# A transformer block with gating: packed loads split by head dimension, second-half sums moved from GpSimd to VectorE, projections reordered, and unread matrix products added

## What was changed

The packed load of a group becomes six transfers instead of four. The one of the keys, whose outermost dimension was 3 copies of 24 rows, becomes three transfers with the 24 rows outermost; those of the queries, which had 3 copies outermost, have the 8 dimensions outermost. Waits of SyncE between the first loads are taken out, and the third maxima's move goes ahead of the loads of sequence 1. The two sums of sequence 1 go from GpSimd to VectorE; ScalarE calls a square root on one element ahead of the gates' products, and the standard deviation of sequence 0 stands earlier among these products. On TensorE the queries are projected ahead of the keys, the transposes of sequence 1 stand ahead of the first lead products, the values of sequence 0 behind two of them, and unread products (`spin`: bfloat16, 512 columns, results never read) stand between the lead tiles: four more ahead of the transposes, nine among the lead tiles.

```diff
@@ -285,7 +285,6 @@
         x2_ready = sem("x2_ready")
         qk_mm, v_mm, qk_ready, parts_ready, v_ready = (
             sem("qk_mm"), sem("v_mm"), sem("qk_ready"), sem("parts_ready"), sem("v_ready"))
-        x2_pool = sem("x2_pool")
         rest_ready, act_made = sem("rest_ready"), sem("act_made")
         part_wr = sems("part_wr", 2)
         ld_ones, ld_qk, ld_max = sem("ld_ones"), sems("ld_qk", HG), sems("ld_max", 2)
@@ -448,14 +447,13 @@
                 heads = slice(4 * hg, 4 * hg + 4)
                 sp.wait_ge(part_wr[b], 16 * 2 * HG)
                 if b:
-                    sp.wait_ge(ld_qk[hg], 16 * 4 * b)
-                sp.dma_start(K9[0:KQ, b, heads, :].rearrange("r h t -> r (h t)"),
-                             k_d[b, :, :, hg].rearrange("i d g t -> (i d) (g t)").unsqueeze(0).to_broadcast(
-                                 [3, 3 * HD, 4 * SEQ])).then_inc(ld_qk[hg], 16)
+                    sp.wait_ge(ld_qk[hg], 16 * 6 * b)
                 for i in range(3):
+                    sp.dma_start(K9[24 * i:24 * i + 24, b, heads, :].rearrange("r h t -> r (h t)"),
+                                 k_d[b, :, :, hg].rearrange("i d g t -> d i (g t)")).then_inc(ld_qk[hg], 16)
                     sp.dma_start(Q9[24 * i:24 * i + 24, b, heads, :].rearrange("r h t -> r (h t)"),
-                                 q_d[b, i, :, hg].rearrange("d g t -> d (g t)").unsqueeze(0).to_broadcast(
-                                     [3, HD, 4 * SEQ])).then_inc(ld_qk[hg], 16)
+                                 q_d[b, i, :, hg].rearrange("d g t -> d (g t)").unsqueeze(1).to_broadcast(
+                                     [HD, 3, 4 * SEQ])).then_inc(ld_qk[hg], 16)
 
             def load_max(u):
 
@@ -470,23 +468,20 @@
             store_parts(0, k_d, kparts)
             sp.wait_ge(parts_ready, 2)
             store_parts(0, q_d, qparts)
-            sp.wait_ge(x2_ready, TB)
-            sp.wait_ge(x2_pool, 1)
+            sp.wait_ge(x2_ready, TB + 1)
             load_packed(0, 1)
             load_max(0)
             load_packed(0, 0)
-            sp.wait_ge(ld_qk[1], 16 * 4)
             load_packed(0, 2)
-            sp.wait_ge(ld_qk[0], 16 * 4)
             sp.wait_ge(parts_ready, 3)
             store_parts(1, k_d, kparts)
             sp.wait_ge(parts_ready, 4)
             store_parts(1, q_d, qparts)
             load_max(1)
             load_packed(0, 3)
+            load_max(2)
             load_packed(1, 0)
             load_packed(1, 1)
-            load_max(2)
             load_packed(1, 2)
             load_packed(1, 3)
             for u in range(3, UNITS):
@@ -587,13 +582,6 @@
                     g.indirect_dma_start(y0_d, bass.IndirectOffsetOnAxis(ap=slots0[:, i, D:W0].bitcast(U32), axis=0),
                                          yrow0[:, i, :], None, bounds_check=2 * N - 1, oob_is_err=False).then_inc(y0_wr, 16)
 
-            second = slice(TB, T)
-            pool.wait_ge(act_made, 1)
-            me.link(g.tensor_tensor(x1[:, second, :], got0[:, second, 0, :], x1[:, second, :], ALU.add))
-            pool.wait_ge(act_made, 2)
-            g.tensor_tensor(x2[:, second, :], got0[:, second, 1, :], x1[:, second, :], ALU.add).then_inc(x2_pool, 1)
-
-
             def first_rest_of(full, rest, parts, b, ready):
                 cols = slice(b * SEQ, (b + 1) * SEQ)
                 pool.wait_ge(qk_ready, ready)
@@ -790,7 +778,7 @@
             def evac_projection(b, n):
                 full, parts, vec, bk = ((kf, kparts, V_BSK, 3), (qf, qparts, V_BSQ, 2))[n]
                 cols = slice(b * SEQ, (b + 1) * SEQ)
-                act.wait_ge(qk_mm, 2 * b + n + 1)
+                act.wait_ge(qk_mm, 2 * b + (n if b else 1 - n) + 1)
                 s.activation(full[:, cols], bank(bk), ACT.Identity, bias=vcol[:, vec:vec + 1])
                 s.activation(parts[:, 0, cols], bank(bk), ACT.Identity, bias=vcol[:, vec:vec + 1]).then_inc(qk_ready, 1)
 
@@ -802,14 +790,20 @@
                 act.wait_ge(rest_ready, k)
                 s.copy(parts[:, 1, b * SEQ:(b + 1) * SEQ], rest).then_inc(act_made, 1)
 
+            def gated(k, t):
+                return s.activation(got0[:, t, k, :], got0[:, t, k, :], ACT.Copy, scale=gate[0][:, k, t:t + 1])
+
+            s.activation(tmp8[0:1, 0:1], ident[0:1, 0:1], ACT.Sqrt)
             act.wait_ge(vc_ready, 1)
-            for k in range(2):
-                for t in range(TB, T):
-                    if k == 0:
-                        act.wait_ge(ld_slots[t // 2], 32)
-                    ins = s.activation(got0[:, t, k, :], got0[:, t, k, :], ACT.Copy, scale=gate[0][:, k, t:t + 1])
-                ins.then_inc(act_made, 1)
+            for t in range(TB, T):
+                act.wait_ge(ld_slots[t // 2], 32)
+                ins = gated(0, t)
+            ins.then_inc(act_made, 1)
+            gated(1, TB)
             std_of(2, 2, [0])
+            for t in range(TB + 1, T):
+                ins = gated(1, t)
+            ins.then_inc(act_made, 1)
             evac_xT(2, V_LN1, [0])
             std_of(2, 2, [1])
             evac_projection(0, 0)
@@ -1314,11 +1308,17 @@
                                        in1=x1[:, t, :], op0=ALU.mult, op1=ALU.add).then_inc(x2_ready, 1)
             dve.wait_ge(x2_ready, TB)
             stats(x2, 2, 0, again=True)
+            second = slice(TB, T)
+            dve.wait_ge(act_made, 1)
+            me.step(v.tensor_tensor(x1[:, second, :], got0[:, second, 0, :], x1[:, second, :], ALU.add))
             scale_of(x2, xn, 2, 0, again=True)
-            dve.wait_ge(x2_pool, 1)
+            dve.wait_ge(act_made, 2)
+            me.wait()
+            v.tensor_tensor(x2[:, second, :], got0[:, second, 1, :], x1[:, second, :], ALU.add).then_inc(x2_ready, 1)
+            dve.wait_ge(x2_ready, TB + 1)
             stats(x2, 2, 1, again=True)
             scale_of(x2, xn, 2, 1, again=True)
-            dve.wait_ge(qk_mm, 2)
+            dve.wait_ge(qk_mm, 1)
             dve.wait_ge(vc_ready, 3)
             v.tensor_scalar(qmask[0], bank(2), hmask[:, 0, 0:1], hmask[:, 1, 0:1], ALU.mult, ALU.add).then_inc(vc_ready, 1)
 
@@ -1740,7 +1740,7 @@
                 u, r = n // MU, n % MU
                 t, b, h = r // 4, u // HG, 4 * (u % HG) + r % 4
                 if r == 0 or n == LEAD:
-                    pe.wait_ge(ld_qk[u % HG], 16 * 4 * (b + 1))
+                    pe.wait_ge(ld_qk[u % HG], 16 * 6 * (b + 1))
                 ring_free("row", n)
                 m.matmul(bank(ring_bank("row", n)), Q9[0:KQ, b, h, t * P:(t + 1) * P], K9[0:KQ, b, h, :],
                          start=True, stop=True).then_inc(s1_mm, 1)
@@ -1820,29 +1820,38 @@
                     ins = tp(ps[:, at, s * P:(s + 1) * P], oT[u % 2][:, s * P:(s + 1) * P], P)
                 ins.then_inc(o_tp, 1)
 
-            for i in range(64):
+            for i in range(68):
                 spin(512)
             transpose_tiles(xn, ln_out, 2 * T, ln_tp, [0])
             for i in range(4):
                 spin(512)
+            project_heads(0, 1)
             project_heads(0, 0)
-            project_heads(0, 1)
-            project_values(0)
+            transpose_tiles(xn, ln_out, 2 * T, ln_tp, [1])
+            pe.wait_ge(vc_ready, 4)
             pe.wait_ge(qk_ready, K_0)
-            pe.wait_ge(vc_ready, 4)
             lead_tiles(0)
             lead_tiles(1)
-            transpose_tiles(xn, ln_out, 2 * T, ln_tp, [1])
+            project_values(0)
             lead_tiles(2)
+            spin(512, 3)
             lead_tiles(3)
+            spin(512, 3)
             project_heads(1, 0)
             lead_tiles(4)
+            spin(512)
             lead_tiles(5)
+            spin(512)
             project_heads(1, 1)
             lead_tiles(6)
+            spin(512)
             lead_tiles(7)
+            spin(512)
             project_values(1)
             lead_tiles(8)
+            pe.wait_ge(qk_ready, K_1)
+            for i in range(3):
+                spin(512, 3)
             max_rows(0, 6)
             pe.wait_ge(qk_ready, V_1)
             def row_tiles(first, end):
@@ -1873,7 +1882,7 @@
                 elif st < TB * UNITS:
                     if st == DIRECT_STEPS:
                         pe.wait_ge(ld_ones, 16)
-                        pe.wait_ge(ld_qk[0], 16 * 4)
+                        pe.wait_ge(ld_qk[0], 16 * 6)
                     if st - 1 in BY_ROWS or st % TB == 0 and st not in BY_ROWS:
                         pe.wait_ge(ld_max[u % 2], 16 * (u // 2 + 1))
                     score_pair(2 * st)
```

## What the kernel has to compute

```python
x = x + tanh(g_xattn[0]) * L0_xattn(layernorm(x), ctx_1024, ...)
x = x + tanh(g_ffn[0])   * L0_ffn(layernorm(x), ...)      # 8 experts, top 2: out = sum_k gate_k * y[slot_k]
x = x + tanh(g_xattn[1]) * L1_xattn(layernorm(x), ctx_1024, ...)
x = x + tanh(g_ffn[1])   * L1_ffn(layernorm(x), ...)   # 24 experts, top 2

# in L1_xattn (x = x * 0.1 first):
nx = ln(x, g_ln1, b_ln1)
q, k, v = heads(nx @ W_sq + b_sq), heads(nx @ W_sk + b_sk), heads(nx @ W_sv + b_sv)
s  = einsum('bhqd,bhkd->bhqk', q, k) * SCALE
so = merge(einsum('bhqk,bhkd->bhqd', softmax(s), v)) @ W_so + b_so
# then cross-attention on ctx_1024 and a feed-forward of width 512
```

## The kernel as it stood

| what | value |
|---|---|
| median of 3 runs | 449.51 us (447.62 to 450.67) |
| profiled execution, its own time | 453.14 us, its span 451.2 us, mean granted TensorE clock 0.911 |
| busy: PE, DVE, ACT, POOL | 396.5, 260.8, 208.8, 115.8 us |
| granted clock, slices 12 to 14 of 40 (135 to 169 us) | 5, 5, 5 tenths |
| granted clock, slices 17 and 18 (192 to 214 us) | 7, 8 tenths |
| chain that ended last | PE 45%, DMA 13%, DVE 10%, ACT 7% |

### One profiled run, no edit

One profiled execution on the slowest core, in us unless ns is written; L12 is line 12 of the kernel. 1 busy time (PEld: TensorE's weight loads), 2 busy tenths in 40 slices (PEclk: granted clock), 3 DMA queues, 4 the chain that ended last, 5 costly groups with the idle time before them and its releaser, 6 DMA issues.

```text
span 451.2 us, 7132 instructions
## 1 busy us (share of the span) xinstructions
PE 396.5 (88%) x2708; PEld 219.4 (49%) x2714; DVE 260.8 (58%) x665; ACT 208.8 (46%) x337; POOL 115.8 (26%) x159
## 2 busy tenths in 40 slices
PE   8899898998989798979999879998799799989980
PEld 3676457963432222312333257664475443658780
DVE  4528942316664437847884278663637947676337
ACT  4224221204552235635778849665555436365310
POOL 3210478652550007200000000001000043563442
PEclk9999699999895559978999999999899999699996
DMA  6399314113223221200000000000599967532142
GB/s 112 110 183 326 120 50 125 42 41 102 48 74 107 74 77 78 80 31 2 3 2 3 0 1 0 2 0 1 206 383 291 268 202 250 180 94 84 25 108 58
DMA packets 33437, 44.45 MB, mean 99 GB/s; under 512 B 3874, under 2 KB 19242, under 8 KB 33404
## 3 DMA queue, kind: packets, MB, share of 16 engines
q1 hardware_dynamic: 30716, 36.99, 27.5%
q0 software_dynamic: 2688, 7.02, 5.5%
HBM read 31.67 MB, written 12.21 MB: 97 GB/s over the span
## 4 chain that ended last, share of the span: by engine, by line
PE 45%; DMA 13%; DVE 10%; ACT 7%; issue 4%; POOL 3%; SPq 2%; DVEq 0%; POOLq 0%; ACTq 0%
PE ps L1810 6%; PE ps L1529 6%; PE ps L1793 5%; PE ps L1745 5%; PE ps L2118 4%; DMA R<-R 4%; DMA R<-q_d 3%; PE ps L2147 2%; DMA R<-h_d,srow 2%; PE ps L1924 2%; PE ps L1757 2%; PE ps L1977 2%; PE ps L1698 2%; PE ps L1933 2%; PE ps L1684 2%
## 5 line engine op out<-in xcount | busy, mean ns | idle before, releaser
L1339 DVE TENSOR_REDUCE early<-ps 128x1 f32<-128x512 f32 x108 | 68.5, 684 | 32.9 <-PE ps L1745 32.6
L843 ACT ACTIVATE R<-ps 128x1024 f32<-128x1024 f32 x64 | 62.7, 1021 | 45.1 <-PE ps L1793 31.8
L1745 PE MATMUL ps<-R 72*128 72x512 bf16 x108 | 43.0, 453 | 4.2 <-DMA R<-q_d 4.0
L1793 PE MATMUL ps<-R 75*128 75x512 bf16 (+1 forms) x120 | 39.8, 425 | 3.9 <-DMA R<-R 3.8
L1529 PE MATMUL ps<-ident,R 128*77 128x128 f32 (+1 forms) x216 | 33.0, 287 | 7.5 <-DMA R<-disp_d 2.1
L1810 PE MATMUL ps<-R,vaug 128*9 128x512 f32 x256 | 38.6, 679 | 0.6 <-ACT R L843 0.6
L1529 PEld LDWEIGHTS ps<-ident,R 128*77 128x77 f32 (+1 forms) x216 | 24.8, 148 | 26.8 <-issue 9.9
L676 POOL DMA_INDIRECT R<-h_d,srow x16 | 16.3, 1019 | 71.4 <-DMA h_d<-ff 66.4
L1533 PE MATMUL ps<-early,ones_b 128*128 128x512 bf16 x95 | 26.6, 433 | 1.8 <-POOL ident L529 1.6
L1745 PEld LDWEIGHTS ps<-R 72*128 72x128 bf16 x108 | 10.6, 105 | 34.7 <-DVE early L1339 12.6
L617 POOL CAST mparts<-early 128x16 bf16<-128x16 f32 x8 | 1.6, 196 | 91.5 <-DVE early L1339 91.3
(11 more groups left out here) (353 smaller groups left out, 735.3 us busy)
## 6 DMA issues: line engine op xcount, KB each, us to landing
R<-in_L_ffn_W_dram SPq DMA_DIRECT2D x1, 6144.0 KB, 21.0
h_d<-R SPq DMA_DIRECT2D x12, 256.0 KB, 3.1
R<-k_d SPq DMA_DIRECT2D x8, 288.0 KB
R<-q_d SPq DMA_DIRECT2D x24, 96.0 KB
R<-in_L_ffn_w_dram SPq DMA_DIRECT2D x1, 2048.0 KB, 16.1
h_d<-ff SPq DMA_DIRECT2D x6, 256.0 KB, 3.4
disp_d<-R SPq DMA_DIRECT2D x1, 1032.0 KB, 12.1
R<-disp_d SPq DMA_DIRECT2D x4, 258.0 KB, 4.0
```

Of the source, the lines that this page charges most:

```text
L843: s.activation(probs[idx % 4], ps[:, 2 * (idx % 2):2 * (idx % 2) + 2, :].rearrange("p b t -> p (b t)"), ACT.Exp, scale=QK_SCALE).then_inc( ...
L1339: v.tensor_reduce(mcol[:, u, col:col + 1], bank(ring_bank("row", n)), AX.X, ALU.max).then_inc(s1_max, 1)
L1745: m.matmul(bank(ring_bank("row", n)), Q9[0:KQ, b, h, t * P:(t + 1) * P], K9[0:KQ, b, h, :], start=True, stop=True).then_inc(s1_mm, 1)
L1793: ins = m.matmul(bank(2 * (idx % 2) + j), K9[0:depth, b, h, kt * P:(kt + 1) * P], Q9[0:depth, b, h, :], start=True, stop=not by_rows)
```

## Expected

TensorE in program order was taken to bound the kernel, slowed by its granted clock and packed loads. Waits 6, half clock 10, later dip 2 and front 2 sum to 20 us off 449.5: 430 us, between 421 and 444.

## Measured

Faster: a run takes 4.8% less time than it did.

The changed kernel took 431.85 us (median of 4 runs, 427.07 to 437.42), the kernel before on the same chip 450.09 us; the ratio is 0.952, with a 95% interval of 0.942 to 0.962.

The account below looks back on a forecast made before the run.

Parts of the forecast that it names:

- loads that feed 3 of 16 engines: Packed loads run at a DMA share of about 0.2; with 24 or 8 rows outermost they should land several times sooner.
- The waits: TensorE's waits for query loads (4.0 us) and moved maxima (3.8 us): most of 7.8 us to go, say 6.
- The clock: Some 34 us of TensorE at half clock could shrink by some 15 us if the clock holds; 10 us counted.
- a later dip: TensorE's clock of 0.7 and 0.8 in slices 17 and 18 should go with its wait, worth 2 us.
- the low clock follows idle stretches that belong to packed loads: TensorE's clock of 0.50 from 140 to 165 us comes after idle time spent waiting for query loads and moved maxima.
- the unread products to help hold the clock: Unread products on TensorE may not hold its clock everywhere, so 10 us is counted instead of some 15.
- The front: Ahead of the lead tiles, the filled 1.77 us idle gap, earlier square-root table and earlier transposes: 2 us gained.
- The four unread products that were to fill the gap ahead of the transposes: TensorE idles 1.77 us before the first transposes; four more unread products fill that gap.
- They cost little, since lead tiles wait for VectorE: The nine unread products among the lead tiles cost little, since those tiles wait for VectorE's maxima.

## Review

### Why the prediction was right, and where its terms were off

**The main cause is the dimension that stands outermost in the packed loads.** With 3 copies outermost, the loads ran at 76 to 82 GB/s while the 16 DMA engines were busy for 0.19 to 0.20 of the time, as in this window of the kernel before (clock, DMA share and GB/s stand last); 3 of 16 would be 0.19:

```profile
175.00:180.00 5.00, 4.81 (x29) 1.61 (x31) 4.65 (x10) 3.16 (x4) 4.92 (x7) 1.00 0.19 79
```

With 8 or 24 outermost, and the number of transfers, bytes and everything else as before, the kernel took 433.9 us against 448.1 (ratio 0.966, interval 0.958 to 0.974), at up to 179 GB/s and a share of 0.58. Taking the form of the loads alone out of the change made it 463.7 us instead of 441.6, slower than the kernel before. The prediction of 430 us with its reason, loads that feed 3 of 16 engines, held: the changed kernel took 431.85 us, though on a second chip it took 441.64 us.

The Trainium skill, "DMA: Bandwidth & Descriptors", section "Rules for kernel authors", says that a small outermost dimension, such as a leading broadcast of c copies, confines a transfer to at most c engines. The trace agrees as far as it goes: a share of 0.19 is 3 of 16, and it rose to 0.58 with 8 and 24 outermost. It gives the mean over the engines, and not which of them worked.

**The waits.** The prediction counted 6 of 7.8 us of waits for query loads and moved maxima to go. All 7.8 us went in the changed kernel. How many go depends on the rest: with only the form of the loads changed to six transfers, one wait of 2.3 us was left, with four transfers and only the order of the rows changed 0.6 us, and with the change less its unread products 3.5 us in two waits. In the whole change TensorE comes to that point later, for it spends 2.2 us more in the lead tiles and then runs at a lower clock; that the loads are in time for this reason is argued, not shown. The waits that went did not all turn into time: in self-attention TensorE's idle time fell from 9.0 to 4.4 us, since 1.56 us of the waits stood just ahead of it, and waits for GpSimd grew from 1.3 to 2.5 us.

**The clock.** Counted: 10 us from half-clock work and 2 from a later dip. Between the first row tile and the last product with the values, TensorE was busy 114.0 us at a mean clock of 0.82 before, and 100.6 us at 0.93 in the first profiled execution of the changed kernel: 13.5 us. A second execution of it had 0.86 and 108.8 us, so 5.2 us. So the 12 us were of the right size for one execution and over twice what the other gave: executions of the same kernel differ there by 8.3 us. This is the window of the kernel before:

```profile
136.00:259.00 123.00, 114.02 (x571) 33.85 (x571) 74.77 (x133) 67.95 (x78) 14.37 (x37) 0.82 0.12 41
```

Reading it: 114.02 us is TensorE's busy time, 0.82 the granted clock of the two levels 1.2 and 2.4 GHz, so somewhat over a third of the stretch ran at 1.2 GHz (2 x 0.18). The idle time here is 9.0 us (123.0 less 114.0), and after 4.4 us (105.0 less 100.6). With four transfers and only the order of the rows changed, the clock was 0.98 and the busy time 96.2 us.

The prediction also said that the low clock follows idle stretches that belong to packed loads. That is half of it. In the kernel before, half clock began right at a wait for a query load, and again, for the later dip, at a wait for moved maxima:

```profile
136.28 2.60 PE L1745 MATMUL ps<-R 72*128 72x512 bf16 x5 [1.56 <-DMA R<-q_d]
197.09 1.00 PE L1793 MATMUL ps<-R 75*128 75x512 bf16 x2 [3.15 <-DMA R<-R]
```

These two went. But the changed kernel has half clock too, from 132 to 139 us and from 156 to 163 us, with no load waited for; in a second execution of it these stretches lasted 13 and 17 us. The first stands behind two short waits for VectorE, the second behind a wait for GpSimd's parts of the maxima, as these lines of the second execution show:

```profile
136.76 1.11 PE L1745 MATMUL ps<-R 72*128 72x512 bf16 x2 [0.44 <-DVE early L1339]
163.03 0.22 PE L1762 MATMUL ps<-ident,mparts 128*48 128x128 bf16 x1 [1.58 <-POOL mparts L608]
```

The second does not come of the changed order: in all six traces where the wait for GpSimd was 1.58 us, three of them of kernels with the old order, a stretch of half clock followed it; in two, the kernel before and the change less its unread products, it was 1.34 us and none followed.

The prediction counted on the unread products to help hold the clock, if not everywhere. That step failed. At the first row tiles, TensorE waits 0.42 and 0.44 us for VectorE with and without the unread products among the lead tiles. Without them the clock stayed at 1.00 in the next 5 us in all four kernels whose loads were changed and that lack them (for instance 1.00 from 130 to 140 us with the unread products taken out of the change); with them it fell in both executions of the change, to 0.69 and then 0.62 or 0.50. Why is not shown; that the unread products keep the clock up at this place is refuted, by one trace without them that differs in nothing else and three that differ in the order of the work too.

**The front.** Counted: 2 us from the reordered front. From the first sum of the gated results to the first lead product it took 13.4 us before (12.4 to 13.9 us in four executions without the changed front) and 11.2 us in all four executions with it: 1.2 to 2.7 us, about as counted. The four unread products that were to fill the gap ahead of the transposes have no part in it, for without them it took 11.2 us as well. Part of it is the table of the square root: ahead of the first standard deviation, its load of 1.28 us stood on the path before, and it is not on it in the changed kernel.

The unread products then took as much back: from the first lead product to the first row tile it took 18.8 us with the unread products in them, 16.6 us without, and 19.2 us before, of which 1.56 us were the wait for a query load. "They cost little, since lead tiles wait for VectorE" was the mis-sized term: nine products between the tiles cost 2.2 us, what the front had gained. From the first sum to the first row tile that makes 29.9 us in both executions of the change, 27.7 us without the unread products, and 30.5 to 32.6 us in the four with the old front. On one chip the kernel was 434.5 us without the unread products and 441.6 us with them; the intervals of their ratios to the kernel before, 0.956 to 0.972 and 0.971 to 0.988, just touch, so that they slow the kernel at its end is likely and not settled.

**What the sum hid.** The 20 us forecast and the 18 us of the medians agree partly by chance; on the second chip the medians lay 9 us apart. In the traces, 23.4 us apart, self-attention gave 17.6 us, 2.2 us were gained ahead of the lead tiles, 0.4 us within them, 0.9 us were lost behind, and 4.1 us came from the stretch ahead of the change, which differs by up to 6 us between executions of one and the same kernel. What the changed order alone does with the faster loads was not tried.

### What to carry to other kernels

Read the DMA share beside the GB/s: a rate that stayed flat at a share near 3/16 while TensorE waited was here the sign of transfers with 3 outermost. Where you see the like, reorder the rows so that a larger dimension stands there, even if the row order of both operands must change for it. A faster transfer that is waited for pays twice when the engine's clock falls behind such waits. Products that nobody reads have to be timed alone: here they held no clock at the first row tiles, and cost 2.2 us in the lead tiles, what the rest of the reordering had gained.

### What the runs showed of the hardware that was not expected

- With six transfers of 96 KB the loads, once spread, went at the pace of SyncE's issue: from 158 to 173 us of the changed kernel it issued one every 0.69 us or so without a pause, each taking 0.64 us, and 98.3 kB in 0.69 us is 142 GB/s, the rate that was measured. The same bytes in four transfers reached 179 GB/s.

```profile
158.69 0.64 SPq L454 DMA_DIRECT2D R<-q_d  x1
159.37 0.64 SPq L452 DMA_DIRECT2D R<-k_d  x1
```

- A move of 12 KB (maxima to the packed operand) took 14.08 us behind four groups of slow loads on the same queue, in the changed kernel with the old form of the loads; TensorE stood still for 10.6 us of it.
- The same kernel ran self-attention's instructions at a mean clock of 0.93 in one execution and 0.86 in another, 8.3 us of TensorE's busy time apart, with no wait for a load in either.
